# Layers one and four of a four-layer graph network: weight product before the gather, adjacency from a transposed copy, similarity in its two used squares

**Profile.** One profiled execution on the slowest core, in us unless ns is written; L12 is line 12 of the kernel. 1 busy time (PEld: TensorE's weight loads), 2 busy tenths in 40 slices (PEclk: granted clock), 3 DMA queues, 4 the chain that ended last, 5 costly groups with the idle time before them and its releaser, 6 DMA issues.

```text
span 1223.7 us, 30667 instructions
## 1 busy us (share of the span) xinstructions
PE 1168.5 (95%) x11472; PEld 1037.0 (85%) x11472; DVE 896.1 (73%) x1983; ACT 586.5 (48%) x1186; POOL 583.7 (48%) x747
## 2 busy tenths in 40 slices
PE   5789999999999999999999999999999999999866
PEld 4678898988989898898989889898988989898755
DVE  3775777777777777777777777777777777778753
ACT  3336454454545445454544545454454545445231
POOL 2416447272644727264472726447272644727150
PEclk9799999999999999999999999999999999999897
DMA  7000002010010201001020100102010010100000
GB/s 221 23 27 23 23 2 66 2 45 21 15 49 0 64 0 43 21 14 51 0 64 0 43 21 13 51 0 64 0 43 21 12 52 0 47 2 27 1 22 18
DMA packets 52726, 37.12 MB, mean 30 GB/s; under 512 B 28166, under 2 KB 47564, under 8 KB 52684
## 3 DMA queue, kind: packets, MB, share of 16 engines
q1 hardware_dynamic: 51816, 36.14, 9.8%
q10 hardware_dynamic: 868, 0.40, 0.2%
HBM read 28.14 MB, written 8.39 MB: 30 GB/s over the span
## 4 chain that ended last, share of the span: by engine, by line
PE 91%; DVE 4%; POOL 2%; ACT 1%; issue 1%; DMA 1%; POOLq 0%; SPq 0%; DVEq 0%
PE bank L981 21%; PE bank L983 20%; PE bank L982 20%; PE bank L1177 7%; PE bank L1085 3%; PE bank L1052 3%; PE bank L1121 2%; PE bank L1063 2%; PE bank L1246 2%; PE bank L1229 2%; PE bank L1042 1%; PE bank L1150 1%; PE bank L1093 1%; PE bank L1219 1%; PE bank L1166 1%
## 5 line engine op out<-in xcount | busy, mean ns | idle before, releaser
L462 POOL TENSOR_SCALAR var<-mv 128x2 f32<-128x2 f32 x128 | 29.2, 228 | 381.3 <-DVE mv L764 381.2
L588 ACT ACTIVATE v<-bank 64x256 f32<-64x256 f32 x256 | 96.8, 378 | 77.5 <-PE bank L983 74.8
L771 DVE TENSOR_SCALAR x<-x,mv,rstd 128x256 f32<-128x256 f32 x256 | 120.2, 516 | 12.0 <-POOL rstd L465 12.0
L760 DVE BATCH_NORM_STATS2 stats<-x 128x6 f32<-128x256 f32 x256 | 96.4, 419 | 4.4
L465 POOL TENSOR_TENSOR rstd<-var,negh 128x2 f32<-128x2 f32 x128 | 91.0, 711 | 10.7
L887 DVE TENSOR_TENSOR hT_lo<-r,hT_hi 128x512 fp32r<-128x512 f32 x64 | 68.7, 1108 | 33.8 <-ACT hT_hi L616 33.8
L534 POOL TENSOR_TENSOR prob<-prob,mix 128x512 f32<-128x512 f32 x64 | 87.8, 1373 | 6.0 <-POOL prob L529 1.9
L529 POOL TENSOR_TENSOR prob<-prob,srec 128x512 f32<-128x512 f32 x64 | 70.8, 1107 | 40.0 <-DVE srec L812 40.0
L576 ACT ACTIVATE pT<-bank 128x512 f32<-128x512 f32 x64 | 34.5, 589 | 98.7 <-PE bank L1063 98.7
L694 DVE TENSOR_TENSOR spT_lo<-bank,spT_hi 128x512 fp32r<-128x512 f32 x64 | 44.2, 691 | 51.1 <-ACT spT_hi L576 51.1
L981 PE MATMUL bank<-wo_hi,oT_hi 128*128 128x256 f32 x256 | 76.0, 297 | 3.6 <-DVE oT_lo L694 3.4
(11 more groups left out here) (213 smaller groups left out, 3908.4 us busy)
## 6 DMA issues: line engine op xcount, KB each, us to landing
xTin<-in_x_t SPq DMA_DIRECT2D x32, 256.0 KB, 2.9
xin<-in_x SPq DMA_DIRECT2D x16, 512.0 KB, 3.7
out_x<-x SPq DMA_DIRECT2D x32, 256.0 KB, 2.2
adjA<-in_adj SPq DMA_DIRECT2D x16, 128.0 KB, 2.6
adjB<-in_adj SPq DMA_DIRECT2D x32, 64.0 KB, 3.2
adjC<-in_adj SPq DMA_DIRECT2D x32, 64.0 KB, 2.3
r<-in_wqkv SPq DMA_DIRECT2D x2, 512.0 KB, 8.5
x<-in_wqkv SPq DMA_DIRECT2D x1, 512.0 KB, 10.5
```

What stands on the lines that cost most here:

```text
L588: ins = act.activation(v[e * N:(e + 1) * N, i, gr, :, :], src[gr * N:(gr + 1) * N, e], ACT.Copy)
L760: dve.bn_stats(stats[layer][:, t, :], src[:, t, :]).then_inc(SEM[f"stats{n}"], 1)
L771: ins = dve.tensor_scalar(x[:, t, :], x[:, t, :], mv[layer][:, t, 0:1], rstd[layer][:, t:t + 1], ALU.subtract, ALU.mult)
```

**Timings so far.**

| what | us |
|---|---|
| time before, median of 3 runs (1226.9 to 1227.48) | 1227.41 |
| the profiled execution, its own time | 1225.61 |
| span of the profiled execution, first to last instruction | 1223.7 |
| PE busy in that span | 1168.5 |
| DVE busy | 896.1 |
| ACT busy | 586.5 |
| POOL busy | 583.7 |

**Reference program.**

```python
# layer one
deg = jnp.sum(adj, axis=-1, keepdims=True)
agg = jnp.einsum('bij,bjf->bif', adj, x) / jnp.maximum(deg, EPS)
cat = jnp.concatenate([x, agg], axis=2)
out = jax.nn.relu(jnp.einsum('bnf,of->bno', cat, W))
# layer two, the counts
H = (adj != 0).astype(x.dtype)
Dn = jnp.einsum('nce,ne->nc', H, w)
Be = H.sum(axis=1)
# layer four
gate = jax.nn.sigmoid(deg * Wd[:, 0] + bd)
xg = x * gate
QK = jax.nn.sigmoid(xg @ Wqk.T + bqk)
scores = jnp.einsum('bnd,bmd->bnm', QK, QK) / math.sqrt(D)
scores = scores * adj
attn = scores / (jnp.sum(scores, axis=-1, keepdims=True) + 1e-06)
out = jnp.einsum('bnm,bmd->bnd', attn, xg)
out = jax.nn.relu(out @ Wl.T + bl + xg @ Wr.T)
```

**Change tried.** Layer one multiplies first: `y1` takes one tile of tokens with both halves of the weights in one product of 512 columns (own half beside the half for the gathered tokens), ACT copies the two halves of the result to `xl[1]` and `yb`, `agg` gathers `yb` with `adjB`, which is now loaded from a transposed copy of the adjacency, so that it is the stationary operand as it stands; DVE divides by the degree and adds. The degree is summed in attention's `mixmat` step from `adjA`. The edges are made in the transposed form, so PE no longer transposes them, and the column counts are a DVE sum.

Layer four does the same: `y3` multiplies the gated tokens with both weight halves, DVE adds the bias while it copies one half out, `sim` computes the two 64x64 squares of each tile alone (each of 64 columns, to the bank's lower and upper 64 partitions), DVE multiplies only those by the transposed adjacency, and `agg3` gathers with that product; a column of ones in `yl` gives the row sum in the same product, and DVE divides each tile afterwards. `turn_s`, `graph_m`, PE's and POOL's `graph_a`, the splits of `agg` and `agg3` and the bias products of `out3` are gone. All four orders are new.

```diff
 PE_ORDER = [
-    ("A", "k", 1), ("A", "k", 2), ("A", "k", 3), ("D", "turn3", 0), ("A", "v", 0), ("B", "turn1", 0),
-    ("B", "graph_a", 0), ("D", "turn3", 1), ("B", "turn1", 1), ("A", "v", 1), ("B", "graph_b", 0), ("D", "qk", 0),
-    ("B", "graph_m", 0), ("D", "qk", 1), ("B", "agg", 0), ("B", "agg", 1), ("D", "sim", 0), ("B", "graph_c", 0),
-    ("B", "mean", 0), ("D", "turn_s", 0), ("A", "score", 0), ("D", "agg3", 0), ("D", "agg3", 1), ("A", "mixmat", 0),
-    ("B", "graph_d", 0), ("D", "out3", 0), ("B", "mean", 1), ("A", "v", 2), ("D", "out3", 1), ("B", "spread", 0),
-    ("B", "spread", 1), ("A", "v", 3), ("B", "up", 0), ("B", "up", 1), ("B", "up", 2), ("B", "up", 3),
-    ("A", "score", 1), ("A", "turnp", 0), ("A", "turnp", 1), ("B", "down", 0), ("B", "down", 1), ("A", "pv", 0),
-    ("N", "q", 0), ("N", "q", 1), ("A", "pv", 1), ("B", "stat", 0), ("B", "down", 2), ("A", "out0", 0),
-    ("B", "down", 3), ("B", "hyper", 0), ("A", "turnp", 2), ("A", "turnp", 3), ("N", "q", 2), ("A", "pv", 2),
-    ("N", "q", 3), ("A", "pv", 3), ("B", "hyper", 1), ("A", "out0", 1), ("N", "k", 0),
+    ("A", "k", 1), ("B", "turn1", 0), ("B", "turn1", 1), ("A", "k", 2), ("D", "turn3", 0), ("D", "turn3", 1),
+    ("A", "mixmat", 0), ("B", "y1", 0), ("D", "qk", 0), ("B", "y1", 1), ("B", "graph_b", 0), ("B", "y1", 2),
+    ("B", "agg", 0), ("B", "y1", 3), ("D", "qk", 1), ("B", "graph_c", 0), ("B", "agg", 1), ("A", "k", 3),
+    ("D", "y3", 0), ("A", "score", 0), ("D", "sim", 0), ("A", "v", 0), ("D", "y3", 1), ("D", "y3", 2),
+    ("D", "agg3", 0), ("D", "y3", 3), ("D", "agg3", 1), ("B", "graph_d", 0), ("A", "v", 1), ("D", "agg3", 2),
+    ("D", "agg3", 3), ("B", "spread", 0), ("B", "spread", 1), ("A", "v", 2), ("B", "up", 0), ("B", "up", 1),
+    ("B", "up", 2), ("B", "up", 3), ("A", "score", 1), ("A", "v", 3), ("B", "down", 0), ("B", "down", 1),
+    ("B", "stat", 0), ("A", "turnp", 0), ("A", "turnp", 1), ("B", "down", 2), ("A", "pv", 0), ("B", "down", 3),
+    ("A", "out0", 0), ("A", "pv", 1), ("A", "turnp", 2), ("A", "turnp", 3), ("B", "hyper", 0), ("A", "pv", 2),
+    ("B", "hyper", 1), ("N", "k", 0), ("A", "pv", 3), ("N", "q", 0), ("A", "out0", 1), ("N", "q", 1), ("N", "q", 2),
+    ("N", "q", 3),
 ]
...
 DVE_ORDER = [
...
+    ("A", "mask", 0), ("B", "turn1", 0), ("B", "turn1", 1), ("D", "turn3", 0), ("D", "turn3", 1), ("B", "graph_a", 0),
+    ("D", "qk", 0), ("A", "mixmat", 0), ("B", "graph_b", 0), ("B", "agg", 0), ("B", "graph_c", 0), ("D", "qk", 1),
+    ("B", "agg", 1), ("D", "y3", 0), ("A", "shift", 0), ("A", "shift", 1), ("D", "sim", 0), ("B", "scale1", 0),
+    ("D", "y3", 1), ("A", "soft", 0), ("D", "y3", 2), ("D", "agg3", 0), ("D", "y3", 3), ("D", "agg3", 1),
+    ("D", "agg3", 2), ("B", "spread", 0), ("B", "spread", 1), ("D", "agg3", 3), ("A", "soft", 1), ("B", "hid_lo", 0),
+    ("B", "hid_lo", 1), ("B", "hid_lo", 2), ("B", "hid_lo", 3), ("A", "shift", 2), ("A", "shift", 3),
+    ("B", "stat", 0), ("D", "scale3", 0), ("A", "soft", 2), ("B", "evict", 0), ("A", "soft", 3), ("A", "pv", 0),
+    ("A", "pv", 1), ("B", "evict", 1), ("A", "norm0", 0), ("B", "evict", 2), ("B", "evict", 3), ("B", "hyper", 0),
+    ("A", "pv", 2), ("A", "pv", 3), ("B", "hyper", 1), ("A", "scale0", 0), ("A", "norm0", 1), ("B", "gated", 0),
+    ("A", "scale0", 1), ("B", "gated", 1),
 ]
...
 POOL_ORDER = [
...
+    ("B", "graph_b", 0), ("B", "agg", 0), ("B", "agg", 1), ("A", "mask", 0), ("A", "soft", 0), ("D", "agg3", 1),
+    ("A", "soft", 1), ("B", "sqsum", 1), ("B", "sqsum", 2), ("B", "sqsum", 3), ("D", "agg3", 3), ("B", "mean_h", 0),
+    ("B", "mean_h", 1), ("A", "soft", 2), ("A", "soft", 3), ("B", "mean_h", 2), ("B", "mean_h", 3),
+    ("N", "split_low", 0), ("A", "norm0", 0), ("B", "gate", 0), ("B", "hyper", 0), ("B", "hyper", 1),
+    ("A", "norm0", 1),
 ]
...
                     sp.wait_ge(*count("mix_sum", a, 1, 1))
+                    apart(sp, a)
+                    sp.wait_ge(*count("degA_ready", a, 1, 1))
...
-                    sp.wait_ge(*count("meanT_ready", b, 1, 1))
+                    sp.wait_ge(*filled("agg", 1, b, 1))
...
+                act.wait_ge(*count("edge_ready", g, 1))
+                apart(act, g)
+                act.wait_ge(*filled("sym", 0, g, 1))
+                act.activation(flat(hTb[:, :, :]), flat(hT0[:, :, :]), ACT.Copy).then_inc(SEM["ht_ready"], 1)
...
+                act.wait_ge(*filled("y1", i, g))
+                if i == 0:
+                    act.wait_ge(*count("sum2_ready", g, 2, 1))
+                    apart(act, g)
+                    act.wait_ge(*count("xg_ready", g, 2, 1))
+                src = bank_of("y1", i)
+                act.activation(xl[1][:, i, :], src[:, 0:D], ACT.Copy)
+                act.activation(yb[:, i, :], src[:, D:2 * D], ACT.Copy).then_inc(SEM["y1_ready"], 1)
...
+                dve.tensor_reduce(degA[:, :], adjA[:, :, :], AX.X, ALU.add).then_inc(SEM["degA_ready"], 1)
...
+                dve.wait_ge(*filled("gT", 0, g, 1))
+                dve.tensor_scalar(hT0[:, :, :], adjB[:, :, :], 0.0, None, ALU.not_equal).then_inc(SEM["edge_ready"], 1)
+                dve.wait_ge(*count("degA_ready", g, 1))
+                dve.tensor_scalar(degm[:, :], degA[:, :], 1e-6, None, ALU.max).then_inc(SEM["degmax"], 1)
+                dve.wait_ge(*count("z_ready", g, 2, 1))
+                dve.tensor_copy(deg[:, :], degA[:, :]).then_inc(SEM["deg_ready"], 1)
                 dve.wait_ge(*count("degmax", g, 1))
                 dve.reciprocal(rdeg[:, :], degm[:, :]).then_inc(SEM["rdeg_ready"], 1)
+                dve.wait_ge(*count("edge_ready", g, 1))
+                dve.tensor_reduce(csum[:, :], hT0[:, :, :], AX.X, ALU.add).then_inc(SEM["csum"], 1)
+                dve.wait_ge(*count("csum", g, 1))
+                dve.tensor_scalar(cntm[:, :], csum[:, :], 1.0, None, ALU.max).then_inc(SEM["cntmax"], 1)
+                dve.wait_ge(*count("cntmax", g, 1))
+                dve.reciprocal(be[:, :], cntm[:, :]).then_inc(SEM["be_ready"], 1)
...
+                dve.wait_ge(*filled("agg", i, g))
+                src = bank_of("agg", i)
+                dve.wait_ge(*count("rdeg_ready", g, 1))
+                for k in range(2):
+                    ins = dve.scalar_tensor_tensor(out=xl[1][:, lo + k, :], in0=src[:, k * D:(k + 1) * D],
+                                                   scalar=rdeg[:, lo + k:lo + k + 1], in1=xl[1][:, lo + k, :],
+                                                   op0=ALU.mult, op1=ALU.add)
+                ins.then_inc(SEM["agg_out"], 1)
...
-                ins = dve.tensor_tensor(flat(sim[:, :, :]), src[:, :], flat(adjC[:, :, :]), ALU.mult)
+                for h in range(2):
+                    at = slice(h * N, (h + 1) * N)
+                    ins = dve.tensor_tensor(sT[at, :, at], src[at, :, at], sT[at, :, at], ALU.mult)
...
+            def y3(g, i):
+
+                dve.wait_ge(*count("y3_hi", g, i + 1))
+                dve.tensor_tensor(yr[:, i, :], bank_of("y3", i)[:, D:2 * D], blr[:, :], ALU.add).then_inc(SEM["y3_ready"], 1)
+
+            def agg3(g, i):
+
+                dve.wait_ge(*filled("agg3", i, g))
+                src = bank_of("agg3", i)
+                dve.tensor_scalar(simeps[:, i:i + 1], src[:, D:D + 1], 64e-6, None, ALU.add).then_inc(SEM["simeps"], 1)
+                dve.wait_ge(*count("simeps", g, i + 1))
+                dve.reciprocal(simrec[:, i:i + 1], simeps[:, i:i + 1]).then_inc(SEM["simrec"], 1)
+                dve.wait_ge(*count("simrec", g, i + 1))
+                apart(dve, g)
+                dve.wait_ge(*count("y3_ready", g, i + 1))
+                dve.scalar_tensor_tensor(out=yr[:, i, :], in0=src[:, 0:D], scalar=simrec[:, i:i + 1], in1=yr[:, i, :],
+                                         op0=ALU.mult, op1=ALU.add).then_inc(SEM["agg3_out"], 1)
+                if i % 2 == 0:
+                    return
+                lo, hi = i - 1, i + 1
...
+            def y1(g, i):
...
+                pe.wait_ge(*emptied("y1", i, g))
+                now_full(product(bank_of("y1", i)[:, :], [(tile_of(x1T, c, i), [w[:, c::C, :] for w in wm]) for c in range(C)],
+                                 [count("turn1_lo", g, c + 1) for c in range(C)]), "y1", i)
+
+            def agg(g, i):
+
+                pe.wait_ge(*count("y1_ready", g, 2 * i + 2))
+                pe.wait_ge(*emptied("agg", i, g))
+                dst = bank_of("agg", i)
+                apart(pe, g)
+                pe.wait_ge(*count("adjB_in", g, 32))
+                for k in range(2):
+                    ins = pe.matmul(dst[:, k * D:(k + 1) * D], adjB[:, 2 * i + k, :], yb[:, 2 * i + k, :], start=True, stop=True)
+                now_full(ins, "agg", i)
...
+            def y3(g, i):
+                pe.wait_ge(*count("turn3_lo", g, C))
+                pe.wait_ge(*emptied("y3", i, g))
+                now_full(product(bank_of("y3", i)[:, :], [(tile_of(xgT, c, i), [w[:, c::C, :] for w in wlr]) for c in range(C)]),
+                         "y3", i)
+
```

(21 more changed lines are left out.)

188 lines of the change are left out of this document (61 added, 127 removed), and 34 rows, old and new, of tables (ACT_ORDER, DVE_ORDER, POOL_ORDER).

**Forecast.** PE's list of instructions, without idle time in the loop, was taken as the bound. With 2.9 us less list and 1.2 of waits a round, thirteen rounds give -22 and the ends -5: 1200 us, eight-in-ten range 1176 to 1225.

**Outcome.** New time over old: 0.9739, so faster.

| kernel | median, us | range, us | ratio to before, 95% interval | span of the profiled execution |
|---|---|---|---|---|
| before | 1227.16 | 1224.25 to 1227.48 | | 1223.7 |
| after | 1194.39 | 1193.22 to 1196.16 | 0.9739, 0.9718 to 0.976 | 1191.5 |

A forecast was written before the change was run, and what follows sets the result against it.

The forecast's parts named there:

- PE's list: PE's instructions in one round: 2.9 us shorter, ends 1.5 and 3.6, so 68.5 us.
- The squares: `sim` as 32 instructions of 64 columns, in overlapping pairs on array halves: 0.9 us in place of 1.79.
- the change of the tiling mode: Between `score` and `sim`: a drain of the array would make the sum 0.1 to 0.2 us a round poorer, altering no case.
- The transposes of the quotient and of the similarity: Four transposes of the divided adjacency and four of the similarity go from PE: 0.44 and 0.50 us a round.
- the joined products: Both weight products, 96 instructions of 256 columns becoming 48 of 512: 0.2 us a round gained, ends 0 and 0.5.
- Layer four's gather: Sixteen instructions that took 1.99 us: with the operand ready, 0.2 us a round taken back, ends 0 and 0.2.
- The waits: PE's waits in the new orders: 0.9 us a round for `out0` behind `pv`, 0.3 for the others together.
- The ends: First round +2 to +4, layer one of group 0 -1 to -2, end -7: together -5 us, ends -9 and +2.
- The dense list: Rival: PE's list stays dense, waits are 0.2 and all shorter steps count, 1186 us; chance 0.14.
- No gain at `sim`: Rival: the squares run one after the other, so no gain of 0.9 a round, 1212 us; chance 0.14.
- DVE becomes the bound: Rival: DVE's idle time shrinks only to 15 us, the round is 73 and the time 1244 us; chance 0.12.
- The waits eat it: Rival: small waits reach 2.7 us a round, or idle PE lowers the clock, costing 1.7 a round; about 1220 us; chance 0.17.

The follow-up runs named there:

- the run that loaded it: The kernel after with 20 idle sums added on DVE in each round, two behind each of ten steps: 1202.3 us, ratio 0.9801.
- the best version: The kernel after with `out0`'s high-part products first and the next input's low halves moved from POOL to DVE, except group 0's: 1185.86 us, ratio 0.967.

**Why the prediction was right, point by point.**

- **PE's list.** I gave 68.5 us. Measured: 69.76 less the three waits (0.53 + 0.31 + 0.11 = 0.95) is 68.81. Inside the sum the parts were off. The squares saved 0.71 where I took 0.9. Their price in pairs was right: the single records of the trace stand 0.058 us apart from pair to pair, 0.93 from the first start to the last. What I had set aside as altering nothing is the change of the tiling mode: the way out takes 0.15 to the next start, where the whole products put back take 0.03. The transposes of the quotient and of the similarity were worth 0.84 where I took 0.94; the joined products 0.11 where I took 0.2. Layer four's gather took 1.73 and not 1.99, 0.25 for 0.2, but not for its operand as I had said: in before its first step and its last take 0.21 each and the others 0.11, and that is again the change, from `score` to the gather and on to the masks. With 0.22 and 0.42 for the edges and the bias as I took them, the parts add up to 2.55 of the 2.60 by which the list fell. Errors of both signs, shown by the runs for the squares, the transposes and the joined products and by the timeline alone for the gather. (The upper end of my sum, 3.6, was too wide: the upper ends of its terms add up to 3.2.)
- **The waits.** I gave 1.2, with `out0` behind `pv` at 0.9 and 0.3 for the rest. Measured: 0.53 and 0.42. The place of the largest was right and named, but it came out at the floor that I gave it, 0.6: DVE's own queue, for which I had added 0.3, adds nothing, since DVE itself stands idle ahead of that low half, for ACT's copy:

```profile
537.34 1.29 DVE L705 TENSOR_TENSOR oT_lo<-bank,oT_hi 128x512 fp32r<-128x512 f32 x2 [0.63 <-ACT oT_hi L597]
```

  That the round came out at 69.7 to the digit is in part luck: the list is 0.3 longer and the waits 0.25 shorter than I took. The sum held as a forecast of what the order costs. What it does not tell is what the order would give back: the runs show that `out0`'s wait hid that of `k` 0 behind it, so that removing it won nothing in the loop.
- **Rounds.** 13 x 1.7 = 22 forecast, 22.0 measured.
- **The ends.** I gave -5 and it is -10.2. The start came out as I took it, 1.8 longer for +2 to +4 and -1 to -2. The wait that I named came: PE's first product waits 16.3 for `wk` where it waited 12.8 for `wq`, and the first `k` 1 stands at 24.72 in place of 21.83. The next round adds 1.4, and the round with layer one's first group gives 2.4 back, up to 1.7 of it by the clock, which falls there in before and not in after. The term that was mis-sized is the end: -12.0 where I took -7. Behind the first transposition of the last layer four, after takes 27.6 us in place of 32.3; the other 7.4 lie in the two rounds ahead of it. At most 2 of the 12 are the clock: 0.89 in the last 68 us in place of 0.86. Which of the shorter steps gave the rest was not tested.
- **DVE.** I gave 58 us a round and it is 56.1: its steps at `y3` and `sim` (L969 and L963, 256 columns out of a bank) took 0.42 where I took 0.48 from the earlier trace rows. The rest of the difference was not looked into.
- **The rivals.** The dense list (1186) is out by the waits; that the best version reaches the same time is chance, since its round is 69.50 and not 68.7. "No gain at `sim`" is out by 1.08 us. "DVE becomes the bound" is out by the run that loaded it. "The waits eat it" came nearest in the experiments: the clock does fall behind a wait of 2.06 us in the loop, as I had read from the start of before, and costs 1.5 where I had worked out 1.7. Behind the waits of 0.37 that the change has in its loop, it never fell. What I did not see as a rival at all was the order: the same steps in the old order are 4.5% slower than before.

**What to carry to other kernels.**

Where one engine has no idle time, price a change by that engine's list from start to start, and then test its order apart from its work: here the new steps in the old order lost 88 us against their own order. A wait that is left in a dense loop can be the first of several chains that end together, as here; before working on it, ask which chain stands next, and look at the ends, where it may be another. A buffer ring is part of the order: a step moved forward may be the fifth fill of four banks. And where two kernels have different orders, divide their times at a mark that stands at the same place of the round in both: by `stat` the start seems 3.6 us shorter, by the round's own first step it is 1.8 longer.

**What the runs showed of the hardware.**

In the loops, the clock of TensorE fell to half for 3.4 us behind seven of twelve waits of 2.06 us, behind one of fifteen waits of 2.01 us (in the run with `down` 3 ahead of `pv` 0), behind five waits of 1.8 and 1.2 us in the run with the old orders, and behind none of 0.37. A fall cost 1.5 us where PE had work for the whole stretch, and nothing where a later wait of PE took it up. Why two kernels with nearly the same wait differ so much stays open. The Trainium skill, TensorE: Matmul & The Clock Gate, section HAM oscillation, describes a fall in every iteration of a loop; here it came in some of them.

The second thing is the price of products on a part of the array in full precision. Products of 64 columns on halves follow each other 0.058 us apart from pair to pair (29 ns each), and on quarters, in `score`, 0.058 from four to four (15 ns each), so the parts do run at the same time. The 32 squares and the 64 products of `score` take 1.08 and 1.09 us all the same, with 0.15 to the next start at the end of each, and the neighbours pay some 0.1 us more at each change between whole and divided array.
